# Latent attention slot of a two-layer decoder: one projection, one group of value matmuls and the mask rows placed differently

## What was changed

In a slot, the projection of row c+1's own values into M[1] moves ahead of the transpose of the second maxima, from behind the second `l_scoresT`. `l_pv` does one pair of heads at a time: for the second unit the first pair stays ahead of the two key turns, and the second goes behind them. The mask row and the row of ones are held on partitions 0 and 64, and each half bank's mask matmul uses its own; that takes one more small load, one more memset and one more VectorE operation.

```diff
--- before.py
+++ after.py
@@ -90,7 +90,7 @@
         sel = wide_sb[:, 6, :].rearrange("p (i k) -> p i k", i=GH)
         sel2 = wide_sb[:, 7, :].rearrange("p (i k) -> p i k", i=GH)
         ones = sb("ones", [128, 128])
-        onesb = sb("onesb", [1, 128], bf16)
+        onesb = sb("onesb", [65, 128], bf16)
         izero = sb("izero", [128, 160])
         lwq = sb("lwq", [128, INNER])
         lwkv = sb("lwkv", [128, 2 * INNER])
@@ -189,8 +189,8 @@
         lr = sb("lr", [128, 24])
         lden = sb("lden", [128, 4])
         tmp, gn, fq, fqT = prod[0], prod[1], fitd, fitr
-        mask_row = sb("mask_row", [1, B * T], u8)
-        bias_row = zz[0][0:1, :, :, :].rearrange("o i h t -> o (i h t)").bitcast(bf16).rearrange("o (b t) -> o b t", b=B)
+        mask_row = sb("mask_row", [65, B * T], u8)
+        bias_row = zz[0][0:65, :, :, :].rearrange("o i h t -> o (i h t)").bitcast(bf16).rearrange("o (b t) -> o b t", b=B)
         mask_col = sb("mask_col", [128, B], u8)
         bias_col = sb("bias_col", [128, B])
 
@@ -250,7 +250,9 @@
             sp.dma_start(ctx[:, :, :], ctx_in.rearrange("b t d -> t b d")).then_inc(s_("in_c"), 16)
             sp.dma_start(sqd_sb[:, :, :], sq_d).then_inc(s_("in_l"), 16)
             sp.dma_start(rowd_sb[:, :, :], rows_d).then_inc(s_("in_l"), 16)
-            sp.dma_start(mask_row[:, :], mask.rearrange("(o b) t -> o (b t)", o=1)).then_inc(s_("in_l"), 16)
+            for a in range(2):
+                sp.dma_start(mask_row[64 * a:64 * a + 1, :], mask.rearrange("(o b) t -> o (b t)", o=1))\
+                  .then_inc(s_("in_l"), 16)
             sp.dma_start(mask_col[:, :], mask_t).then_inc(s_("in_l"), 16)
             sp.dma_start(lwq[:, :], l_wq).then_inc(s_("in_l"), 16)
             sp.dma_start(lwkv[:, :], l_wkv).then_inc(s_("in_l"), 16)
@@ -260,7 +262,7 @@
                 sp.dma_start(out[b], x_res[:, b, :]).then_inc(s_("stored"), 16)
             sp.wait_ge(s_("stored"), 16 * B)
 
-        IN_A, IN_B, IN_W, IN_C, IN_L = 5 * 16, 3 * 16, 6 * 16, 2 * 16, 7 * 16
+        IN_A, IN_B, IN_W, IN_C, IN_L = 5 * 16, 3 * 16, 6 * 16, 2 * 16, 8 * 16
 
 
         @block.tensor
@@ -564,8 +566,8 @@
                 pe_until.wait_ge("l_qkT", 3 * c + 3)
                 pe_until.wait_ge("l_mx", 2 * c + v)
                 for a in range(2):
-                    put(halfA[a].rearrange("p (k f t) -> p k f t", k=2, f=2)[:, :, 0, :], onesb[:, :],
-                        bias_row[:, c:c + 1, :].broadcast_to([1, 2, T]), stop=False)
+                    put(halfA[a].rearrange("p (k f t) -> p k f t", k=2, f=2)[:, :, 0, :], onesb[64 * a:64 * a + 1, :],
+                        bias_row[64 * a:64 * a + 1, c:c + 1, :].broadcast_to([1, 2, T]), stop=False)
                 for k in range(2):
                     for a in range(2):
                         j, r = 2 * v + k, rows64(a)
@@ -596,20 +598,20 @@
                 pe_until.wait_ge("l_mm", 2 * c + v + 1)
                 put(M[2][:, 0:T], lmm[v][:, :], identb[:, :]).then_inc(s_("l_mT"), 1)
 
-            def l_pv(c, v):
+            def l_pv(c, v, k):
                 if c == 0:
                     pe_until.wait_ge("va_clear", 2)
                 pe_until.wait_ge("l_P", 2 * (2 * c + v + 1))
                 pe_until.wait_ge("l_va", 2 * c + 2)
                 pe_until.wait_ge("l_o", 2 * c + v)
-                for k in range(2):
-                    for a in range(2):
-                        h = 4 * v + 2 * k + a
-                        w = (2 * k + a) * (LD + 1)
-                        for f in range(2):
-                            last = put(OB[:, w:w + LD + 1], lprob[v][:, a, k, f, :], va[c % 2][:, f, h, :],
-                                       start=f == 0, stop=f == 1)
-                last.then_inc(s_("l_pv"), 1)
+                for a in range(2):
+                    h = 4 * v + 2 * k + a
+                    w = (2 * k + a) * (LD + 1)
+                    for f in range(2):
+                        last = put(OB[:, w:w + LD + 1], lprob[v][:, a, k, f, :], va[c % 2][:, f, h, :],
+                                   start=f == 0, stop=f == 1)
+                if k == 1:
+                    last.then_inc(s_("l_pv"), 1)
 
             def l_turn(c, k, bank):
                 for j in range(4):
@@ -660,7 +662,7 @@
                 pe_until.wait_ge("d_P", NU)
                 pe_until.wait_ge("d_mx", NU)
                 pe_until.wait_ge("d_x", B)
-                pe_until.wait_ge("l_bias", 2)
+                pe_until.wait_ge("l_bias", 3)
                 for c in range(B + 3):
                     on, nxt, prev = 0 <= c < B, 0 <= c + 1 < B, 0 <= c - 1 < B
                     n = c + 1
@@ -697,13 +699,11 @@
                     if nxt:
                         pe_until.wait_ge("l_sq", 3 * n + 1)
                         put(M[0][:, :], lcT[n % 2][:, 1, :], lwkv[:, 0:INNER]).then_inc(s_("l_qk"), 1)
+                        pe_until.wait_ge("l_sq", 3 * n + 2)
+                        put(M[1][:, :], lcT[n % 2][:, 0, :], lwkv[:, INNER:]).then_inc(s_("l_v"), 1)
                     if on:
                         l_max(c, 1)
                         l_scoresT(c, 1)
-                    if nxt:
-                        pe_until.wait_ge("l_sq", 3 * n + 2)
-                        put(M[1][:, :], lcT[n % 2][:, 0, :], lwkv[:, INNER:]).then_inc(s_("l_v"), 1)
-                    if on:
                         l_shift(c, 1)
                     if 0 <= c - 2 < B:
                         pe_until.wait_ge("l_fqT", c - 1)
@@ -711,7 +711,8 @@
                         put(M[2][:, 0:D], fqT[:, :], f1T[:, :]).then_inc(s_("l_f1"), 1)
                     if on:
                         pe_until.wait_ge("l_ox", c)
-                        l_pv(c, 0)
+                        l_pv(c, 0, 0)
+                        l_pv(c, 0, 1)
                     if nxt:
                         pe_until.wait_ge("l_sq", 3 * n + 3)
                         put(M[0][:, :], lcT[n % 2][:, 1, :], lwkv[:, INNER:]).then_inc(s_("l_v"), 1)
@@ -719,7 +720,7 @@
                         pe_until.wait_ge("l_qkn", 3 * n + 1)
                         l_turn(n, 0, 1)
                     if on:
-                        l_pv(c, 1)
+                        l_pv(c, 1, 0)
                     if nxt:
                         pe_until.wait_ge("m_out", c - 1)
                         pe_until.wait_ge("l_qkn", 3 * n + 2)
@@ -727,6 +728,8 @@
                         pe_until.wait_ge("l_va", 2 * n + 2)
                         pe_until.wait_ge("l_qkn", 3 * n + 3)
                         l_turn(n, 2, 0)
+                    if on:
+                        l_pv(c, 1, 1)
                     t = c + 2
                     if 0 <= t < B:
                         pe_until.wait_ge("l_qkT", 3 * n + 1 if nxt else 0)
@@ -955,7 +958,7 @@
                     l_in(1)
 
             def latent_attention():
-                act_until.wait_ge("l_bias", 2)
+                act_until.wait_ge("l_bias", 3)
                 for c in range(B + 3):
                     on, nxt, prev = 0 <= c < B, 0 <= c + 1 < B, 0 <= c - 1 < B
                     n = c + 1
@@ -1239,7 +1242,8 @@
                 link(v.memset(izero[:, :], 0.0))
                 link(v.memset(izero[:, :].rearrange("p (i e) -> p i e", e=40)[:, :, 0:HD], 1.0))
                 link(v.memset(ones[:, :], 1.0))
-                link(v.memset(onesb[:, :], 1.0))
+                for a in range(2):
+                    link(v.memset(onesb[64 * a:64 * a + 1, :], 1.0))
                 link(v.memset(mm_hl[:, :], 0.0))
                 for i in range(2):
                     link(v.memset(lmm[i][:, :], 0.0))
@@ -1502,8 +1506,10 @@
             def l_bias():
                 dve.wait_ge(s_("in_l"), IN_L)
                 dve_until.wait_ge("d_ST", NU)
-                v.tensor_scalar(bias_row[:, :, :], mask_row[:, :].rearrange("o (b t) -> o b t", b=B), -1.0, 1e30,
-                                ALU.add, ALU.mult).then_inc(s_("l_bias"), 1)
+                for a in range(2):
+                    v.tensor_scalar(bias_row[64 * a:64 * a + 1, :, :],
+                                    mask_row[64 * a:64 * a + 1, :].rearrange("o (b t) -> o b t", b=B), -1.0, 1e30,
+                                    ALU.add, ALU.mult).then_inc(s_("l_bias"), 1)
                 v.tensor_scalar(bias_col[:, :], mask_col[:, :], -1.0, 1e30, ALU.add, ALU.mult)\
                  .then_inc(s_("l_bias"), 1)
```

## What the kernel has to compute

```python
def _L1_xattn_ref(x, latents, mask, ln_x_w, ln_x_b, ln_l_w, ln_l_b, Wq, Wkv, q_scale, k_scale, Wo, ln_o_w, ln_o_b):
    ...
    x = layer_norm(x, ln_x_w, ln_x_b)
    latents = layer_norm(latents, ln_l_w, ln_l_b)
    q = latents @ Wq
    kv_input = jnp.concatenate([x, latents], axis=1)
    kv = kv_input @ Wkv
    k, v = jnp.split(kv, 2, axis=-1)
    ...
    q, k, v = map(to_heads, (q, k, v))
    q = l2norm(q) * q_scale
    k = l2norm(k) * k_scale
    sim = jnp.einsum('bhid,bhjd->bhij', q, k) * SCALE
    full_mask = jnp.concatenate([mask, jnp.ones((b, m), dtype=bool)], axis=1)[:, None, None, :]
    ...
    sim = jnp.where(full_mask, sim, max_neg)
    attn = jax.nn.softmax(sim.astype(jnp.float32), axis=-1).astype(sim.dtype)
    out = jnp.einsum('bhij,bhjd->bhid', attn, v)
    out = out.transpose(0, 2, 1, 3).reshape(b, m, INNER)
    return layer_norm(out @ Wo, ln_o_w, ln_o_b)
...
x = x + _L1_xattn_ref(ctx_1024, _layernorm(x, axis=-1), mask_BxS2_bk0, ...)
x = x + _L1_ffn_ref(_layernorm(x, axis=-1), L1_ffn_weight, L1_ffn_bias)
```

## Baseline

| what | value |
|---|---|
| median of 3 runs | 859.91 us (857.45 to 860.34) |
| the profiled execution | 851.4 us, its span 849.6 us |
| busy share: TensorE, VectorE, ScalarE, GpSimd | 82%, 73%, 44%, 43% |
| granted TensorE clock, mean of the span | 0.945 |
| 522 to 841 us: TensorE busy, granted clock | 286.4 of 319.0 us, 0.97 |
| one latent slot, 679.64 to 699.28 us: busy TensorE, VectorE, ScalarE, GpSimd | 18.01, 13.96, 10.74, 6.15 us, clock 1.00 |

### One profiled run, no edit

How to read it: one execution, slowest core, us unless ns; L and a number is a source line. 1 busy time by engine, 2 the same in 40 slices (tenths; PEclk the granted TensorE clock), 3 DMA queues, 4 the chain that set the end, 5 groups by cost and what they waited for, 6 DMA issues and landing times.

```text
span 849.6 us, 21307 instructions
## 1 busy us (share of the span) xinstructions
PE 698.9 (82%) x8523; PEld 459.5 (54%) x8524; DVE 622.6 (73%) x1455; ACT 373.2 (44%) x723; POOL 366.6 (43%) x571
## 2 busy tenths in 40 slices
PE   3389999976999984258888898999989999999974
PEld 2245566544666662135555555666666666666663
DVE  5757899984899984646999866477777767767654
ACT  1236656521444443213333354555555555555530
POOL 6216667654444435475676432233322333332220
PEclk9999999996999996758999999999999999999995
DMA  8000000000000000000000000000000000000000
GB/s 279 23 1 2 3 2 2 3 2 1 2 2 2 2 2 1 0 1 2 3 2 2 3 2 2 1 5 4 5 4 4 4 4 4 5 4 5 4 7 7
DMA packets 8643, 8.82 MB, mean 10 GB/s; under 512 B 1185, under 2 KB 7265, under 8 KB 8418
## 3 DMA queue, kind: packets, MB, share of 16 engines
q1 hardware_dynamic: 8546, 7.47, 2.8%
HBM read 6.42 MB, written 1.05 MB: 9 GB/s over the span
## 4 chain that ended last, share of the span: by engine, by line
PE 57%; DVE 27%; issue 6%; POOL 5%; ACT 4%; DMA 0%; SPq 0%; ACTq 0%; POOLq 0%; DVEq 0%
PE sA L272 18%; PE M L272 15%; PE OB L272 11%; PE sB L272 7%; DVE mx L1375 4%; DVE big L1350 4%; DVE lmx L1484 2%; DVE mm_hl L1382 2%; DVE rden L1319 2%; PE M L616 2%; DVE fitr L1365 1%; ACT lrow L917 1%; DVE mm_hl L1383 1%; DVE xn_all L1234 1%; PE M L678 1%
## 5 line engine op out<-in xcount | busy, mean ns | idle before, releaser
L1375 DVE TENSOR_REDUCE mx<-sA 128x8 f32<-128x1024 f32 x64 | 78.1, 1221 | 35.0 <-PE sA L272 33.5
L823 ACT ACTIVATE probs<-sB 128x1024 f32<-128x1024 f32 x64 | 65.5, 1024 | 76.3 <-PE sB L272 76.3
L1156 POOL TENSOR_TENSOR big<-big,lr 128x512 f32<-128x512 f32 x48 | 48.7, 1042 | 87.6 <-ACT lr L924 87.6
L272 PE MATMUL sA<-zz,qk 32*128 32x512 f32 x256 | 78.3, 686 | 3.7 <-POOL zz L1079 3.7
L1017 POOL TENSOR_SCALAR rs<-mom 128x1 f32<-128x1 f32 (+1 forms) x100 | 19.5, 195 | 132.3 <-DVE mom L1231 125.0
L272 PE MATMUL sB<-zz,qk 32*128 32x512 f32 x256 | 76.3, 671 | 0.0
L1079 POOL TENSOR_TENSOR zz<-qk,head_sb 128x512 f32<-128x512 f32 x64 | 65.2, 1039 | 12.2 <-ACT qk L878 11.0
L272 PE MATMUL M<-lwkv,xcT 128*128 128x512 f32 x128 | 69.5, 625 | 0.0
L1021 POOL TENSOR_TENSOR rs<-rs,col_sb 128x1 f32<-128x1 f32 (+1 forms) x100 | 56.8, 568 | 8.3
L272 PE MATMUL OB<-probs,vz 128*32 128x128 f32 x1536 | 51.8, 276 | 4.9 <-DVE oT L1321 2.2
L1234 DVE TENSOR_SCALAR xn_all<-x_res,mom,rs 128x128 f32<-128x128 f32 x80 | 44.5, 579 | 14.8 <-POOL rs L1021 14.8
(11 more groups left out here) (278 smaller groups left out, 1789.2 us busy)
## 6 DMA issues: line engine op xcount, KB each, us to landing
x_res<-x_dram SPq DMA_DIRECT2D x4, 256.0 KB, 3.5
wide_sb<-wide_in_dram SPq DMA_DIRECT2D x1, 1024.0 KB, 5.8
out_dram<-x_res SPq DMA_DIRECT2D x16, 64.0 KB, 1.5
lwkv<-l_wkv_dram SPq DMA_DIRECT2D x1, 512.0 KB
sqx_sb<-sq_x_dram SPq DMA_DIRECT2D x1, 384.0 KB, 5.7
rope_sb<-rope_in_dram SPq DMA_DIRECT2D x1, 320.0 KB, 7.5
sqd_sb<-sq_d_dram SPq DMA_DIRECT2D x1, 256.0 KB
lwq<-l_wq_dram SPq DMA_DIRECT2D x1, 256.0 KB
```

The source lines that it names most:

```text
L272: return nc.tensor.matmul(dst, lhsT, rhs_, start=start, stop=stop, skip_group_check=True)
L823: a(half_of(probs[c % 3], u), sB[:, :].rearrange("p (h t) -> p h t", t=T), ACT.Exp, scale=SCALE)\
L1156: p.tensor_tensor(qkn[n % 2][:, k, :].rearrange("p (h e) -> p h e", e=LD), qkr[n % 2][:, k, :].rearrange("p (h e) -> p h e", e=LD), spanne ...
L1375: v.tensor_reduce(mx[hf][:, :], sA[:, :].rearrange("p (h t) -> p h t", t=T), AX.X, ALU.max)\
```

## Timing with the edit

Run time went down by 3.2%.

The changed kernel took 831.05 us (median; 830.62 us the fastest) beside 858.68 us before: ratio 0.9682, 95% interval 0.964 to 0.9725. One of its four executions, at 843.12 us, was a slow one and is left out of the ratio. Taken again with the kernel before on one chip it was 831.39 us against 854.79 us, ratio 0.972 (0.9682 to 0.9758). It is faster, by 23 to 28 us, where 15.5 us was forecast. The forecast of 844.5 us was counted from 859.91 us, the median of the kernel before at that time.

A forecast was written before the change was run, and what follows sets the result against it. TensorE was taken to set the pace in 19.64 us latent slots. 0.47 + 0.55 + 0.16 less some stall, 1.1 us per slot, over 15 slots 16.5 us, less about 1 us at the start: net 15.5, 844.5 us (840 to 851).

The forecast's parts named there:

- the places where TensorE waited: Three short TensorE waits per latent slot: second maxima, 0.47 us; sA, 0.70 us; and fitr, which was to stay.
- the three removed or shortened pieces: Per latent slot: second maxima's wait 0.47 us, 0.55 us of the sA wait, 0.16 us of the bias rows.
- the 0.15 us of stall that it allowed: At the second key turn, behind GpSimd's products: everything moves 0.47 us earlier together, so 0.15 us of stall was allowed.
- the wait for the second maxima: TensorE's wait in each latent slot, 0.47 us, to be removed by the own values projection standing there.
- the 0.70 us wait at sA: TensorE's wait from the turned keys; earlier turns hide the copy, but VectorE's fq binds, so about 0.55 us is kept.
- The start of the stage: Second mask row operation, 1.21 us of VectorE ahead of the first latent scores, of which about 1 us shows.
- The strongest rival: Projection delays second maxima's transpose and shift by 1.05 us, nothing is hidden: about 862.5 us; no separate chance given.

## Review

### Why the prediction was wrong

The direction, the places where TensorE waited and the three removed or shortened pieces were right; the size was not. The prediction gave 844.5 us (840 to 851) by 1.1 us per slot over 15 slots less 1 us. Its own terms, 0.47, 0.55 and 0.16 us less the 0.15 us of stall that it allowed, give 1.03 us. The kernel took 831.05 us, and its slot shrank from 19.64 us to 17.96 us, by 1.68 us. The three parts, each by itself or taken away by itself, come to 1.07 us (the projection), 0.47 us (the value halves) and 0.12 us (the mask rows).

**The step that failed: the wait for the second maxima was priced by its recorded idle time.** The prediction took 0.47 us for filling this wait with the own values projection, and took the projection's old place to be free of any cost. Moving the projection alone took 1.07 us off the slot (19.64 to 18.57 us) and brought the kernel from 855.06 to 840.88 us. This is the main cause of the measured outcome, and of the miss. It has three parts, told apart by a run in which the projection stood right behind the transpose of the second maxima: the wait stayed, but the projection no longer stood between the transposed scores and the shift (slot 19.26 us).

- Standing in the wait was worth 0.69 us (19.26 to 18.57 us), not 0.47 us. Most of it is the true length of the wait. In the trace after, the four matmuls of the two projections in a row and the transpose behind them start at 657.44, 657.97, 658.40, 658.83 and 659.26 us, so a projection at this place holds TensorE for 0.96 us when work follows it. Before, the transpose started 1.59 us after the same projection: 1.59 - 0.96 = 0.63 us lost, of which the record showed 0.47 us as idle and hid 0.16 us under the projection's last record. The other 0.06 us is the moved projection itself, which costs 0.86 us right behind the first one and some 0.93 us behind the transpose. The Trainium skill (Perfetto Trace Analysis, Tensor Engine Instruction) says that the profiler estimates the end of a TensorE instruction and does not observe it; the trace agrees: the records of the two projections run to 657.44 + 1.99 = 659.43 us, 0.17 us past the start of the transpose behind them.
- The projection's neighbours were worth 0.24 us. It uses all 128 rows of the array and stood between two groups of 64-row matmuls, the transposed scores and the shift. With the wait left in place and only the order changed, the same matmuls took 2.07 us instead of 2.31 us. The order before went from 128 rows to 64 twice and back twice in this stretch, the new one once each. The Trainium skill (TensorEngine Tiling (Array Packing), Key Properties) says: "Changing tiling mode (not just tile) drains the TensorE"; the trace agrees in that each of the two changes saved was worth about 0.12 us. That this is a drain and not another cost of the mixed order was not tested apart from that: the shift's weight load, for one, started together with its first matmul before (687.76 us) and 0.11 us ahead of it after (660.29 and 660.40 us).
- About 0.14 us follow from it, 0.10 us of it at the first turn. That turn has to wait for GpSimd's first product, whose end lies 0.11 to 0.12 us ahead of the turn's weight load in both orders, and the products start 2.04 us behind the shift instead of 2.21 us. Before, ScalarE's copy of the projected values (687.86 to 688.46 us) stood just ahead of the second unit's exponentials, which started 0.60 us behind the shift instead of 0.43 us, and the products follow these. The prediction had no term for this.

**The value halves: nearly right.** The prediction kept 0.55 us, saying that the quantising chain on VectorE would bind before all of the 0.70 us wait at sA was won. From the first values matmul to the fq transpose it was 696.70 - 688.41 = 8.29 us and became 668.72 - 661.04 = 7.68 us (the next slot's transpose starts at 668.72 us), 0.61 us less, and VectorE's fq ends 0.15 us ahead of its transpose now instead of 0.60 us. Alone, the halves took 0.47 us off a slot, and the kernel from 855.06 to 848.90 us. The stall that the prediction allowed at the second key turn, 0.15 us, was there, at 0.25 us (1.13 instead of 0.88 us for the two key turns), behind GpSimd's third product.

**The mask row halves: right in kind, a little too large, and net nothing.** The prediction gave 0.16 us per unit; the mask matmul pair took 0.21 us instead of 0.31 us, 0.10 us per unit. Alone the row halves took 0.21 us off a slot, both units' worth; once the other parts were in it was 0.12 us. The pair that opens the slot wins nothing then: the fq transpose, which waits for VectorE, stands 1.47 us behind it with the row halves and 1.48 us without. So the prediction was right to count one unit of the two.

**The start of the stage: less than half of its price seen.** The second mask row operation of VectorE delayed the first mask matmul by 1.2 us, where 1 us was forecast. But TensorE's wait there grew from 0.81 us to 2.04 us, and in the 5.8 us after it the granted clock was 0.71, with 0.50, the lower level of 1.2 GHz, from 527 to 529 us; without the row halves it was 1.00. All three traces with the row halves show this fall and none of the five without them. The first slot took 17.31 us instead of 15.85 us, 1.5 us more. So the row halves cost 2.7 us once and win 0.12 us in each of 15 slots, 1.8 us: with and without them the kernel took 831.39 and 832.13 us on one chip, no difference beyond the intervals.

**The strongest rival** was that the moved projection would delay the second maxima's transpose by its whole length. It did not. The transpose starts 1.82 us behind the projections' start instead of 1.59 us, so 0.23 us later, and the shift behind it comes 0.94 us sooner.

**The sum.** From the first to the last mask matmul of the latent stage it is 24.0 us less; 15 slots of 1.68 us, less the 1.5 us of the first one, give 23.7 us. 24.0 us less 1.2 us ahead of the first mask matmul is 22.8 us, and 23.4 us was measured on one chip. The first comparison's 27.6 us holds some 4 us more, which no slot shows; the kernel before took 858.68 us there and 854.79 us on the other chip, while the changed one took 831 us both times. Why the first figure of the kernel before was higher was not settled; the trace of the kernel before is of an execution of 851.4 us, and the granted clock of the stages ahead varies from trace to trace. So of the 13.5 us between 844.5 and 831.05 us, 7.3 us are the mis-sized slot with its start (22.8 instead of 15.5 us), 1.2 us is the later, lower figure of the kernel before (858.68 instead of 859.91 us), and some 5 us stay open.

### What to carry to other kernels

Price a wait of TensorE by the distance between starts, less the distance that the same matmuls have when work follows them; here the idle record showed 0.47 us of 0.63 us. Keep matmuls that use the same number of rows together when the order is free, and look at the neighbours of the place that work leaves, not only of the place that it goes to, and at what the engines behind it do at its old time: here a copy on ScalarE left the way of the exponentials. One-off work ahead of a dense stage costs more than its length where it holds up TensorE: its wait grew by 1.2 us, and the first slot, at the lower clock that followed, took 1.5 us more.

### What the runs showed of the hardware

- A maxima transpose, sixteen 64-row matmuls and a full height projection, up to the start of four 64-row matmuls, took 2.31 us with the projection between the sixteen and the four, and 2.07 us with it ahead of the sixteen.
- In two full height projections in a row behind 64-row matmuls, the first of four 512-column matmuls took 0.53 us to the next start, the others 0.43 us, while their records say 0.59 to 0.70 us.
- Two one-row matmuls of 256 columns took 0.31 us to the next start on the same rows and 0.21 us on partitions 0 and 64.
- A single wait of 2.04 to 2.05 us ahead of the latent stage was followed by a granted clock of 0.71 over the next 5.8 us in three traces of two kernels; a wait of 0.81 us at the same place was followed by 1.00 in five traces.
